# Seven more products of ones for TensorE in the second part of the first layer item's slot

## The edit

A function `keep_busy_first(n)` is added: n products of the bf16 identity with 512 columns of the mask tile, written to bank 0 of `tb`, whose result nobody reads; they wait for nothing. In slot 0 TensorE does three of them ahead of the second mask product, two ahead of the last transposition of queries and keys, and two between that transposition and the second group of scores. Nothing else changes.

```diff
+            def keep_busy_first(n):
+
+                for k in range(n):
+                    mm(tb[:, 0, :], idb[:], wmask[:, 0:1, :].to_broadcast([P, 2, UW // 2]), start=True, stop=True)
+
...
                     transpose_qk(s, 1)
                     values(s, 1)
                     scores(s, 0)
+                if s == 0:
+                    keep_busy_first(3)
                 if s == ITEMS:
                     keep_busy_late(9)
...
                 if s >= 1:
                     factors(s - 1)
+                if s == 0:
+                    keep_busy_first(2)
                 if s < ITEMS:
                     transpose_qk(s, 3)
+                if s == 0:
+                    keep_busy_first(2)
                 if s == ITEMS:
                     keep_busy_late(5)
```

## The program it belongs to

```python
def attn_layer(x, Wqkv, qs, ksc, Wo):
    q, k, v = jnp.split(x @ Wqkv, 3, -1)
    ...
    q = l2norm(q) * qs
    k = l2norm(k) * ksc
    ...                                   # rotary factors on q and k
    out = local_attention(q, k, v)        # windows of 32, each sees itself and the one before
    ...
    return out @ Wo
def ffn_layer(x, g, bln, W1, b1, W2, b2):
    ...
    xn = (x - mu) / jnp.sqrt(var + 1e-05) * g + bln
    a, gate = jnp.split(xn @ W1 + b1, 2, -1)
    return a * jax.nn.gelu(gate, approximate=False) @ W2 + b2
...
for i in range(DEPTH):
    x = attn_layer(shift_tokens(x), Wqkv[i], q_scale[i], k_scale[i], Wo[i]) + x
    x = ffn_layer(shift_tokens(x), ln_g[i], ln_b[i], W1[i], b1[i], W2[i], b2[i]) + x
```

## Where the time went without the edit

| | before |
|---|---|
| device time, median of 3 runs | 318.81 us (318.17 to 319.62) |
| device time of the profiled execution | 317.07 us |
| span of its slowest core (core 7) | 315.3 us |
| spans of its cores 0, 3, 4 | 313.4, 313.5, 313.8 us |
| spans of its cores 1, 2, 5, 6 | 314.5, 314.9, 315.0, 314.6 us |
| TensorE busy on core 7 | 289.9 us (92%) |
| VectorE, ScalarE, GpSimd busy on core 7 | 238.2, 206.3, 134.8 us |

### Its profile

How to read it: one execution, slowest core, us unless ns; L and a number is a source line. 1 busy time by engine, 2 the same in 40 slices (tenths; PEclk the granted TensorE clock), 3 DMA queues, 4 the chain that set the end, 5 groups by cost and what they waited for, 6 DMA issues and landing times.

```text
span 315.3 us, 10934 instructions; the slowest of 8 cores (313.4 to 315.3 us)
## 1 busy us (share of the span) xinstructions
PE 289.9 (92%) x4457; PEld 199.2 (63%) x4457; DVE 238.2 (76%) x552; ACT 206.3 (65%) x434; POOL 134.8 (43%) x183
## 2 busy tenths in 40 slices
PE   7888888888999999999999899999999999999892
PEld 2554553345776777767767577776776767767651
DVE  2777965583978969698797896979879797896234
ACT  5667972335496784957849568496685966758360
POOL 3920000292653836438364383643836438163000
PEclk9999999997999999999999999999999999999997
DMA  4799000001011214324142232422424211101000
GB/s 112 171 312 309 29 2 0 2 25 45 3 38 56 76 58 128 94 68 132 54 135 86 81 107 62 134 89 75 129 55 128 85 53 53 47 0 56 2 0 17
DMA packets 16015, 24.50 MB, mean 78 GB/s; under 512 B 2931, under 2 KB 6942, under 8 KB 15966
## 3 DMA queue, kind: packets, MB, share of 16 engines
q1 hardware_dynamic: 15312, 23.58, 25.6%
q10 hardware_dynamic: 654, 0.22, 0.3%
HBM read 18.08 MB, written 0.13 MB: 58 GB/s over the span
## 4 chain that ended last, share of the span: by engine, by line
PE 38%; DVE 23%; issue 12%; ACT 6%; POOL 3%; DVEq 0%; ACTq 0%; POOLq 0%
PE rawb L1202 9%; DVE cs L1040 9%; PE tb L1274 7%; PE attn L1232 4%; ACT sq L895 4%; PE tb L1309 3%; PE tb L1301 2%; DVE nrm L1064 2%; PE attn L1263 2%; PE tb L1289 2%; PE attn L1216 2%; PE tb L1294 2%; PE rawb L1320 1%; DVE xn L1113 1%; DVE tb L1106 1%
## 5 line engine op out<-in xcount | busy, mean ns | idle before, releaser
L858 POOL TENSOR_TENSOR part<-cs 128x256 f32<-128x256 f32 x48 | 35.0, 728 | 94.9 <-DVE cs L1040 94.8
L1040 DVE TENSOR_TENSOR cs<-rawb,rots 128x1024 f32<-128x1024 f32 x48 | 58.5, 1219 | 7.9 <-ACT sq L895 7.5
L1202 PE MATMUL rawb<-w,X 128*128 128x512 f32 x96 | 53.3, 640 | 2.9 <-issue 1.3
L865 POOL TENSOR_TENSOR part<-part,nrm 128x512 f32<-128x512 f32 x48 | 49.0, 1042 | 11.6 <-DVE nrm L1069 10.5
L895 ACT ACTIVATE sq<-rawb 128x512 f32<-128x512 f32 x48 | 28.6, 595 | 26.8 <-PE rawb L1202 26.8
L859 POOL TENSOR_TENSOR part<-cs 128x256 f32<-128x256 f32 x48 | 34.9, 728 | 0.0
L1045 DVE TENSOR_REDUCE sums<-sq 128x16 f32<-128x1024 f32 x24 | 29.2, 1215 | 2.6 <-ACT sq L895 2.4
L1232 PEld LDWEIGHTS attn<-kT,qT 64*32 64x32 f32 x1536 | 23.0, 108 | 11.4 <-ACT kT L935 10.0
L1216 PE MATMUL attn<-idf,part 128*128 128x128 f32 x192 | 29.0, 273 | 1.2 <-POOL part L865 1.0
L902 ACT ACTIVATE lns<-nrm 128x16 f32<-128x16 f32 x24 | 5.2, 217 | 37.5 <-DVE nrm L1052 37.5
L1232 PE MATMUL attn<-kT,qT 64*32 64x64 f32 x1536 | 26.9, 220 | 0.7 <-ACT kT L935 0.7
(11 more groups left out here) (213 smaller groups left out, 615.2 us busy)
## 6 DMA issues: line engine op xcount, KB each, us to landing
w<-w_qkv_dram SPq DMA_DIRECT2D x36, 256.0 KB, 3.3
Vs<-V SPq DMA_DIRECT2D x24, 195.0 KB, 2.7
w<-w_dram SPq DMA_DIRECT2D x18, 192.0 KB, 3.3
wo<-w_o_dram SPq DMA_DIRECT2D x12, 256.0 KB, 3.8
Vs<-V SPq DMA_DIRECT2D x6, 130.0 KB, 3.7
g_wqk_in<-g_qk_dram SPq DMA_DIRECT2D x2, 256.0 KB, 5.0
qks<-qk_scale_dram SPq DMA_DIRECT2D x1, 384.0 KB, 5.3
rotb<-rot_dram SPq DMA_DIRECT2D x1, 256.0 KB, 4.7
```

The costliest lines, as they stand in the source:

```text
L858: nc.gpsimd.tensor_tensor(dst[:, :, 0, :], c[:, :, 0, :], t[:, :, 1, :], ALU.add)
L865: nc.gpsimd.tensor_tensor(p3, p3, nrm[:, 2, UH * u:UH * u + UH].unsqueeze(2).to_broadcast([P, UH, HD]), ALU.mult).then_inc(scaled, 1)
L1040: nc.vector.tensor_tensor(dst, src, tab, ALU.mult).then_inc(turned, 1)
L1202: mm(rawb[:, u % 2, :], X[:, l % 2, at(s % 2)], w[:, l % 2, UW * UNITS[u]:UW * UNITS[u] + UW], start=True, stop=True).then_inc(raw_ready, 1)
```

## On the chip

Run time stayed within half a per cent, down by 0.42%.

| | before | after |
|---|---|---|
| device time, median (20 runs each) | 319.05 us | 317.08 us |
| ratio of the two, 95% interval | | 0.9958 (0.9938 to 0.9977) |
| device time of the profiled execution | 317.07 us | 318.10 us |
| span of its slowest core | 315.3 us (core 7) | 316.3 us (core 3) |
| spans of its other cores | 313.4 to 315.0 us | 312.3 to 314.9 us |

By the ratio the kernel is faster by 0.42%, 1.3 us; the two medians differ by 1.97 us (0.62%), which lies just inside the interval. In a second comparison, beside other kernels, the same change had 0.9932 (0.9910 to 0.9955). Executions in which a whole die ran at a lower clock, some per cent slower, are left out of every ratio and mean here.

The account below looks back on a forecast made before the run. TensorE was taken as the bound once core 7's clock halves after the slot 0 gaps; -1.55 us for the slow stretch and +0.05 us for delay gave 1.5 us less, 317.3 us, range 316.5 to 318.9.

Parts of the forecast that it names:

- The half clock behind the gaps of slot 0: End of slot 0, core 7: after TensorE idles 1.73 us in all, its clock is 1.2 GHz from 73 us.
- the seven products fit in the gaps and delay next to nothing: Slot 0, 69.5 to 72.9 us: seven products, about 1.5 us, fill gaps of 0.69, 0.35 and 0.69; delay 0 to 0.1.
- the 0.05 us allowed for it: Slot 0: the delay from the added products, entered in the sum as +0.05 us.
- a core at full clock takes about 3.36 us from the second scores to the second transposition of probabilities: Slot 0, before: core 4 at 2.4 GHz takes 3.36 us for this stretch, core 7 4.91 us.
- The half clock was said to last some 2.7 us: Core 7, from 73 us on: the granted clock is 0.50, or 1.2 GHz, for some 2.7 us.
- the clock would stay up on every core: With the gaps filled, TensorE works through nearly all of 69 to 73 us and every core keeps its clock.
- the slowest core end like core 4: End of the kernel: the slowest core ends like core 4, 1.5 us earlier, at 317.3 us.
- The sum: Whole kernel: -1.55 us for the slow stretch and +0.05 us for the delay, 1.5 us earlier, 0.47%.
- -1.55 for the half clock: Slot 0, second scores to second transposition of probabilities: 1.55 us lost on core 7 against core 4, regained by the change.

## Review

### Why the prediction was right in the time and incomplete in the cause

The forecast was 317.3 us, 1.5 us (0.47%) under the 318.81 us of before; 317.08 us was measured, and the ratio of 0.9958 is 1.3 us. The main cause of the outcome is not the one that was forecast, which is its smaller part. The layers run in 13 pipelined slots of about 19.4 us each, slot 0 the first; "half clock" is a TensorE clock of 1.2 GHz instead of 2.4. Two things changed:

- **A stall of TensorE in slot 6, some 105 us behind the change, went away: 0.56 to 1.00 us by core, 0.82 us in the mean, on all eight cores.** Before, TensorE stood for 0.94 to 1.38 us at the start of a projection with nothing to wait for, and the slot took 20.0 to 20.4 us; after, 19.42. What took it away is the number of TensorE instructions ahead of it, seven matmuls and their weight loads more, and not the filled gaps: with five of the older products cut into twelve of the same columns, and nothing else changed, the stall was gone and the mean span of the cores fell by 0.85 us, the time to 0.9967 of before (0.9942 to 0.9991).
- **The half clock behind the gaps of slot 0 went away.** This is what was forecast. It is worth 1.54 us on a core that falls, but only some cores fall: 5 of 8 in the profiled execution of before, 1 of 8 in each of two other traced kernels that leave the gaps open. With three products in the first gap alone, which keep the clock up and leave the stall, the mean span fell by 0.38 us only, and the time by 0.2% (0.998, interval 0.9944 to 1.0015, no sure gain). The granted clocks of all executions say how rare the falls are. A fall behind the gaps takes a core's mean clock from 0.996 to 0.989. Over all cores the mean was 0.9905 in 57 executions of the kernel before and 0.9924 to 0.9939 in the comparisons of the four kernels that fill one gap or more of slot 0 and change nothing else. The difference is that of a fall on 2 to 4 cores of 8 in each execution, worth some 0.4 to 0.7 us in the mean span; this is an estimate.

With three products in the first gap and as many instructions as the change has, the time was 0.9933 of before and the mean span 1.42 us lower; with the change itself in its second comparison 0.9932 and 1.30 us.

Point by point:

- That the seven products fit in the gaps and delay next to nothing was right: 4.45 us between the two groups of scores before and after; the 0.05 us allowed for it was 0.00. With fourteen the delay is 0.79 us.
- That a core at full clock takes about 3.36 us from the second scores to the second transposition of probabilities, where one at half clock took 4.91, was right: core 7 took 3.37 us after. The half clock was said to last some 2.7 us; it lasted to about 76.6 us (from 76 to 77 us the granted clock was still 0.70 in the mean), which doesn't touch the sum, as the loss was read from start times. No core fell behind the gaps in any of the seven traces of kernels that fill at least one of them, 56 cores; 7 of 24 did in the three that fill none. That all three gaps have to be filled was not claimed, and isn't so: either the first or the last two were enough in the one execution traced of each, and the mean clocks of all their executions (0.9934 and 0.9924) agree.
- **That the clock would stay up on every core, and the slowest core end like core 4, which had kept its clock before, failed.** Cores 3, 4 and 5 of the profiled execution after fell to 1.2 GHz at 36 us, in the global part, for up to 10 us, and core 3 ended at 316.3 us, where core 7 without a fall ended at 313.2. The execution of before that was read had none of these falls, and one execution was taken for all. With three more products in the 0.61 us gap ahead of that place no core fell there, the slowest core's span was 313.2 us, and the ratio to before was 0.990 (0.9876 to 0.9927).
- **The sum lacked the term of the stall.** It was -1.55 for the half clock and +0.05 for the delay. The parts that were measured, in mean spans, are -0.85 for the stall and for the clock -0.38 with the stall still there and -0.57 with the stall gone on both sides. That the forecast met the time is luck: the missing 0.8 us made up for what the slowest core gave away, half-clock stretches elsewhere, and falls at 72 us that are rarer than the one execution said. How much each of the two gave away on the slowest core was not measured apart.

How the stall comes about can be read from the traces. It belongs to TensorE's own stream ("issue", no semaphore), and it is tied to the count of TensorE's instructions. In the four traced kernels that have it in slot 6 (0, 6 or 8 instructions more than before), 4,790 to 4,795 recorded instructions of TensorE lie ahead of the one that is held up, on each of the 32 cores; a core with a count under 4,795 has as many records fewer in all. In the kernel with 28 more it stands three slots earlier, behind 2,743 to 2,747 of them: 2,048 instructions or 8 times 256 before. The Trainium skill, on the page "Runtime: NRT & Kernel Launch", section "Instruction fetch mechanics", says that each engine's instructions are refilled in blocks of 16 KiB, 256 instructions, by a queue of the sequencer's own, and that crossing a block is mostly hidden. The profile agrees on the size, with the queue of instructions (packets, MB, share):

```profile
q8 instruction: 35, 0.57, 0.8%
```

that is 0.57 MB / 35 = 16 KB each. On the word "mostly" it shows the rest: where it is not hidden, one crossing costs this kernel 0.56 to 1.00 us, and up to 1.45 us where few instructions were added.

The times of single packets in this queue show when that is so. Just ahead of the stall, or around it where few instructions were added, TensorE does 128 small value products with 128 weight loads, 256 instructions, in 2 us. On all 40 cores with the long stall the next packet starts 0.46 to 0.90 us after the first of these products, takes 0.88 to 1.43 us, and TensorE goes on 1.28 to 1.60 us after its end. That is what a block would show that comes later than the products use up the one before. On all 40 cores of the five traces with 14 or 20 instructions more, the packet starts 1.27 to 2.03 us before the first of these products, and no stall follows in slot 6. So the added instructions change when the next block is fetched, against the products that use it up. No run delayed a fetch alone, and what starts one is not shown; that it hangs on a wait of the program ahead of the value products is a guess.

### What to carry to other kernels

An added instruction acts in two ways, by what it does and by shifting all that follows in its engine's stream; a control with as many instructions and no more work tells the two apart. Look for idle time put down to "issue" on the engine that bounds the kernel (here 1.3 us in one piece, in the waits and among the costliest groups of the page): it can be had without touching the mathematics. And where several cores race, one profiled execution is one draw: read the spans of all cores over many runs before the slowest core's state is taken for the kernel's.

### What the runs showed of the hardware that was not expected

- TensorE can stand for 0.85 to 1.5 us in full flow with no wait, at one place in 4,457 matmuls, set by the number of its instructions: near 177 us with 0, 6 or 8 more, near 120 us with 28 more, nowhere with 14 or 20 more (one core with 20 more stood for 0.34 us at 119 us, and three cores of other kernels for 0.4 us at 42 or 43 us, in the global part).
- The clock falls to 1.2 GHz after gaps no longer than 0.6 to 0.7 us, on some cores and not on others that show the same gaps: at a gap of 0.61 us at 36 us on 17 of 64 traced cores, in stretches of 3 to 10 us. In the traced executions the granted clock had its two levels, 0.50 and 1.00, and nothing between but windows that hold a change; so it is told by the Trainium skill as well ("TensorE: Matmul & The Clock Gate", section "Part 1: The HAM clock gate"), and the trace agrees.
- A stretch of 10 us at half clock in the global part costs the core about 3 us (316.3 us of span against 313.2), while 3 us at half clock in the layers' first slots cost 1.5. At full clock VectorE is busy for 4.82 of 5 us in that part and TensorE for 4.21, so TensorE has slack there; in the first slots it had none (busy for 3.00 of the 3 us from 73 to 76 us on core 7 before).
